# One VectorE multiply per lot of four edge tiles instead of four (or two), in a four-layer graph network

**Trace summary.** How to read it: one execution, slowest core, us unless ns; L and a number is a source line. 1 busy time by engine, 2 the same in 40 slices (tenths; PEclk the granted TensorE clock), 3 DMA queues, 4 the chain that set the end, 5 groups by cost and what they waited for, 6 DMA issues and landing times.

```text
span 9314.4 us, 105465 instructions
## 1 busy us (share of the span) xinstructions
PE 5799.2 (62%) x23676; PEld 4383.2 (47%) x23677; DVE 5286.6 (57%) x11679; ACT 2273.9 (24%) x5999; POOL 7002.4 (75%) x6541
## 2 busy tenths in 40 slices
PE   4667666666666666666665555555556555555555
PEld 3444444445666666666653333343434433333334
DVE  6666666666887887787884444444444333333333
ACT  1000000005777777777760000000000000000000
POOL 6777777772777777777767777777776777777776
PEclk7776777777555555555556666666666667676667
DMA  3111111115777777777760000000000000000001
GB/s 72 25 25 25 25 26 25 25 25 191 225 222 219 225 223 223 220 223 221 223 181 17 12 12 12 12 12 12 12 12 17 12 12 12 12 12 12 12 12 17
DMA packets 598628, 724.91 MB, mean 78 GB/s; under 512 B 339211, under 2 KB 432395, under 8 KB 595461
## 3 DMA queue, kind: packets, MB, share of 16 engines
q0 software_dynamic: 289664, 543.79, 23.1%
q1 hardware_dynamic: 308937, 180.80, 6.8%
HBM read 684.32 MB, written 40.12 MB: 78 GB/s over the span
## 4 chain that ended last, share of the span: by engine, by line
POOL 45%; issue 30%; DMA 15%; DVE 8%; PE 1%; DVEq 1%; POOLq 1%; SPq 0%; ACT 0%; ACTq 0%
POOL grow L498 29%; POOL arena L498 15%; DMA grow<-table,idx 14%; DVE arena L977 7%; POOL selfrow L506 0%; DVEq L968 0%; POOLq L496 0%; SPq L370 0%; POOLq L516 0%; PE ps L1313 0%; DVEq L983 0%; PE ps L1282 0%; PE ps L1278 0%; PE ps L1312 0%; DMA x<-in_x 0%
## 5 line engine op out<-in xcount | busy, mean ns | idle before, releaser
L498 POOL DMA_INDIRECT grow<-table,idx x4728 | 4939.7, 1045 | 1562.4 <-issue 1270.3
L1242 PE MATMUL ps<-arena,onehot 128*128 128x256 f32 x9456 | 3885.4, 572 | 2487.1 <-DVE arena L977 1831.2
L1242 PEld LDWEIGHTS ps<-arena,onehot 128*128 128x128 f32 x9456 | 2389.6, 278 | 3693.9 <-issue 3306.8
L498 POOL DMA_INDIRECT arena<-table,idx x1664 | 1844.2, 1108 | 654.2 <-issue 506.2
L560 ACT COPY idx<-tabs 128x4 int32 (+1 forms) x1604 | 302.4, 194 | 6194.7 <-DMA grow<-table,idx 6163.7
L1242 PE MATMUL ps<-msg,onehot 128*128 128x32 f32 x3328 | 791.5, 402 | 877.0 <-DVE msg L1113 877.0
L977 DVE TENSOR_TENSOR arena<-grow,mask 128x256 f32<-128x256 f32 x1576 | 567.5, 422 | 1329.6 <-DMA grow<-table,idx 1329.6
L977 DVE TENSOR_TENSOR arena<-grow,wmask 128x256 f32<-128x256 f32 x1576 | 567.8, 422 | 1289.0 <-DMA grow<-table,idx 1289.0
L1242 PEld LDWEIGHTS ps<-msg,onehot 128*128 128x128 f32 x3328 | 750.2, 330 | 904.2 <-issue 904.2
L1331 PE MATMUL ps<-t,arena 128*128 x3328 | 956.0, 402 | 0.0
L1331 PEld LDWEIGHTS ps<-t,arena 128*128 128x128 f32 x3328 | 858.8, 318 | 0.1
(11 more groups left out here) (203 smaller groups left out, 3539.6 us busy)
## 6 DMA issues: line engine op xcount, KB each, us to landing
arena<-step_rows SPq DMA_DIRECT2D x416, 256.0 KB, 4.5
grow<-table,idx POOLq DMA_INDIRECT x4728, 2.4
arena<-table,idx POOLq DMA_INDIRECT x1664, 4.5
table<-arena SPq DMA_DIRECT2D x24, 1088.0 KB, 5.1
attr<-in_edge_attr SPq DMA_DIRECT2D x388, 64.0 KB, 2.0
table<-h SPq DMA_DIRECT2D x18, 256.0 KB, 2.4
edge_rows<-arena SPq DMA_DIRECT2D x1, 2496.0 KB, 8.4
selfrow<-self_loop_table,selfidx POOLq DMA_INDIRECT x98, 3.5
```

Of the source, the lines that this page charges most:

```text
L498: pool.indirect_dma_start(out=to[:, k, u, :], out_offset=None, in_=tableD[l], in_offset=bass.IndirectOffsetOnAxis(ap=idx[:, k, u:u + 1], a ...
L1242: last = mm(ps[:, bass.ds(w[u], rhs.shape[-1])], onehot[:, k, u, :], rhs, start=False, stop=True, skip_group_check=True)
```

**Timings so far.**

- median of 3 runs: 9306.98 us (9301.41 to 9316.51)
- the profiled execution: 9316.51 us, span 9314.4 us
- busy: PE, VectorE (DVE), ScalarE (ACT), GpSimd (POOL): 62%, 57%, 24%, 75%
- chain that ended last, by engine: POOL 45%, issue 30%, DMA 15%, DVE 8%
- gathers into `grow` (layers 0, 2, 3), L498: 4728, 1045 ns each; idle before them 1562.4 us, of it "issue" 1270.3 us
- `spread` multiplies, L977: 3152, 422 ns each; idle before them 2618.6 us, all for the gather's DMA
- one-hot, L968, float32: 1182, 684 ns each
- half products, L1106: 832, 1217 to 1219 ns each

**Reference program.**

```python
# layer 0
msg = relu(node_inputs[src] + edge_inputs);  agg = segment_sum(msg, dst)
# layer 1 (16 bases, 86 relations)
xb  = einsum('ei,bio->ebo', h[src], weight)
msg = einsum('eb,ebo->eo', w_comp[etype], xb)          # times an attention value per edge, then segment_sum
# layer 2
agg = segment_sum(norm[:, None] * x[src], dst)
# layer 3
h_N = segment_sum(feat[src], dst)
```

**Change tried.**

`spread` (layers 2 and 3) issues one multiply over the lot's four tiles, 1024 elements per partition, instead of four of 256. `products` (layer 1) issues one over four tiles, 2048 elements per partition, instead of two of 1024. The operands and the values are the same.

```diff
             def spread(k, rows_, factors):
 
-                for u in range(HB):
-                    last = tt(wmsg[:, k, u], rows_[:, k, u].unsqueeze(1).to_broadcast([P, WB, D]),
-                              factors[:, k, u].unsqueeze(2).to_broadcast([P, WB, D]), ALU.mult)
-                last.then_inc(msg_ready[k], 1)
+                tt(wmsg[:, k], rows_[:, k].unsqueeze(2).to_broadcast([P, HB, WB, D]),
+                   factors[:, k].unsqueeze(3).to_broadcast([P, HB, WB, D]), ALU.mult).then_inc(msg_ready[k], 1)
...
             def products(i, k):
 
                 dve.wait_ge(msg_ready[(k - 2) % LOTS], i + (BEFORE[1] + (1 if k < 2 else 2)))
-                for u in range(0, HB, 2):
-                    two = slice(u, u + 2)
-                    last = tt(prods[k % 2][:, two, :, :], g1[:, k, two, 0:MSG].rearrange("p u (o b) -> p u o b", o=D),
-                              coef[:, k, two].unsqueeze(2).to_broadcast([P, 2, D, BASES]), ALU.mult)
-                last.then_inc(row_used[k], 1)
+                tt(prods[k % 2][:, :, :, :], g1[:, k, :, 0:MSG].rearrange("p u (o b) -> p u o b", o=D),
+                   coef[:, k].unsqueeze(2).to_broadcast([P, HB, D, BASES]), ALU.mult).then_inc(row_used[k], 1)
```

**Predicted.** GpSimd's back-to-back gathers were taken to bound layers 1 to 3, VectorE counting only where its instructions hold up a gather. Sum: 9307 + 220 (layers 2 and 3) + 150 (layer 1) = 9677 us, range 9520 to 9800.

**Outcome.** Run time went up by 3.1%.

The changed kernel takes 9608.19 us (median of 4; 9591.71 to 9610.77) where the kernel before takes 9311.74 us (median of 4): ratio 1.0314, 95% interval 1.0288 to 1.0339. That is slower by 3.1%, some 296 us.

The account below looks back on a forecast made before the run.

Parts of the forecast that it names:

- What bounds the kernel: Layers 1 to 3: GpSimd's gathers run back to back and VectorE waits, so VectorE time saved is worth nothing by itself.
- A gather ends about 0.82 us after the instruction that holds it: All touched layers: a gather starting inside a tensor_tensor ends about 0.82 us after it; undisturbed, it takes 0.95 us.
- The 0.86 us: Layer 1: a gather was read as ending 0.86 us after the first of the two half products.
- Layers 2 and 3: +0.28 us a lot, +220 us: Merged multiply in layers 2 and 3: third gather +0.78 us, fourth -0.45 us; 0.28 us taken for 788 lots, +220 us.
- The net +0.33 us: Layers 2 and 3, per lot: third gather's +0.78 us and fourth's -0.45 us together, before the allowance for phase.
- the 0.05 us taken off for such lots: Layers 2 and 3: 0.28 us a lot taken instead of 0.33, since some lots meet later in phase.
- Layer 1: +0.7 us a pair, +150 us: Merged product in layer 1: longer waits of gathers, 0.7 us for each of 208 pairs, +150 us.
- the step behind the 0.7 us: Layer 1: a gather arriving in a product's first half waits 1.1 us longer, one in the second half loses nothing.
- The rival: Layers 2 and 3: gathers enter inside long instructions, onehot ends 0.2 us earlier a lot, 160 us less; chance of faster 0.06.

**Why the prediction was right in direction and near in size.**

The change was slower by 3.1%, since a VectorE multiply with two operands in SBUF (the on-chip memory) holds a gather that GpSimd starts during it, GpSimd's gathers set the kernel's time, and the merged multiplies are two to three times as long. The number that shows it: with the merged multiplies replaced by equally long sums that read one operand the kernel takes 8973 us, against 9608 us with the multiplies; gathers beside the sums take 0.95 us, where gathers held by the multiplies take 1.8 to 2.0 us in layers 2 and 3 and up to 3.1 us in layer 1.

- **What bounds the kernel.** The prediction said: gathers back to back, VectorE time worth nothing by itself. Right. VectorE was busy 200 us less and the kernel took 296 us longer; in the trace of the changed kernel GpSimd and its 0.3 us gaps are 94% of the chain that ended last.
- **A gather ends about 0.82 us after the instruction that holds it.** Right for the longer ones too: 0.81 us after a 1.23 us multiply and 0.82 us after a 2.28 us product. The 0.86 us that the prediction read after the first half product is 0.82 us as well: the two halves together take 2.35 us but overlap a little, and the first lasts 1.22 us, not half of 2.35. The Trainium skill, page "SBUF — State Buffer", section "Who interferes with whom", says that a VectorE instruction with two SBUF inputs contends with a GpSimd instruction that reads SBUF. The Trainium skill, page "SBUF — State Buffer", section "Summary: rules for kernel authors", adds that the second of the two to issue is blocked until the first finishes. The traces agree on VectorE's side: a gather that started 0.06 us after the multiply took 1.98 us. They do not show the reverse: in a lot where the two started 0.03 us apart the gather took 0.95 us, but the multiply only 1.28 instead of 1.23 us, so it did not wait for the gather's end. The Trainium skill, page "SBUF — State Buffer", section "Who interferes with whom", also reports a probe in which tensor_tensor did not stall a DMA; the indirect gathers here were held by it, and for them the measurement decides.
- **Layers 2 and 3: +0.28 us a lot, +220 us.** The mechanism was right: the third gather of a lot waits out the whole multiply, and the fourth misses the onehot and gets part of it back. The size was somewhat too large. Between the traces the two layers grew by 99 and 98 us, 0.25 us for each of 788 lots; with this part of the change alone they grew by 81.5 and 85 us, and the timed difference was +190 us (interval 155 to 227). The net +0.33 us that the prediction read from one lot holds for a typical lot: the median from multiply to multiply went from 5.65 to 5.97 us. But between one lot in five and one in four escapes: in the 788 lots 610 gathers lasted more than 1.7 us, and the 0.05 us taken off for such lots was too little.
- **Layer 1: +0.7 us a pair, +150 us.** Right in sign, not settled in size. Between the two traces the layer grew by 151 us. With this part of the change alone the timed difference was only +77 us (interval 50 to 104), 0.37 us a pair. That the traces come so near to 150 us is luck, since the step behind the 0.7 us failed: it let a gather arrive in the second half of a product and lose nothing. Gathers start every 1.25 us (0.95 and the 0.3 us gap), so the first to meet a product starts at most 1.25 us into it and is held to its end; the next then starts about 1.2 us into the second product, just past its middle, and takes 1.90 us. In the changed kernel 400 gathers start inside a product and are held, none later than 1.22 us into its 2.28 us, 194 of them about 1.2 us in. With the self-loop gathers, which the prediction left out, the gathers of the layer took 363 us beyond 0.95 us each before and 486 us after, 0.59 us more a pair. The split product has a price of its own that the prediction lacked: a gather can miss the hand-over between two back-to-back products. With only the multiplies of layers 2 and 3 merged, 44 gathers of layer 1 took 4.3 us each, and the layer 2807.9 us, against 2722.9 us in the trace of the kernel before. The kernel before itself took 9372 us beside these runs, against 9312 us beside those of the whole change. Whether such gathers made that difference, in which case the +77 us are too few, is open: there is no trace of it.
- **The rival, about 9150 us if gathers could get in inside a long instruction.** It did not happen. Cutting layer 1's product finer instead, one instruction per tile and the four-piece multiplies of layers 2 and 3 kept, took the kernel to 9255 us, 121 us under the kernel before on that chip, though VectorE worked longer on each product. It could have given more: 58 gathers of layer 1 missed the hand-overs and took 2.4 to 5.3 us, 201 us beyond 0.95 us each.
- **After the prediction, one reading of mine fell.** I held that the form scalar_tensor_tensor does not hold gathers, because layer 0's gathers beside it take 0.95 us. With the merged multiplies in that form the kernel took 9632 us, and a gather beside one 1.90 us. Layer 0's gathers of 0.95 us all start within 0.02 us of the start of such an instruction, where one short instruction hands over to the next; 99 others beside them took longer in the kernel before already, most of them about 1.3 us.

**What to carry to other kernels.**

Where GpSimd issues the gathers that set the time, VectorE's instruction overhead is cheap and the length of one two-operand instruction is dear: look at how long a gather lasts beside each VectorE instruction, against one that runs alone, before merging any. Cut such instructions short, but look at the longest gathers afterwards, as a hand-over between two instructions without a pause is an entry that some gathers miss. A sum that reads one operand held nothing here; carry that to no other operation with one operand before you have seen a gather beside it. Whether an instruction holds a gather is read from gathers that start well inside it; one that starts at a boundary proves nothing.

**What the runs showed of the hardware that was not expected.**

- scalar_tensor_tensor (multiply by 1.0, then multiply) of 1024 elements held gathers as tensor_tensor did: the mean gather into `grow` was 1082 ns against 1085 ns, and the whole kernel took 1.0286 of before, against 1.0314.
- A sum over an axis of length one, 1220 and 2276 ns long, held none: the mean gather of layer 1 fell from 1108 to 953 ns, and of 1416 gathers that started inside such a sum none took over 0.96 us. The Trainium skill, page "SBUF — State Buffer", section "Who interferes with whom", says that tensor_reduce never contends on trn2, and this trace agrees.
- Four instructions of 512 elements take VectorE 2.5 us a lot where two of 1024 take 2.35, and the kernel was 1.3% faster.
- Between back-to-back two-operand instructions a gather sometimes did not get in at all. With layer 1's product in halves 44 gathers that started just after the second half product waited for the end of the fourth (4.3 us each); with eight instructions of 0.69 us in a row 48 took more than 4 us.
